# A two-expert block on one core: residual rows stored to the output in token order, finished rows added there by an indirect transfer, 16 bytes per token sorted

### What is the reference?

```python
x = x + ga * mixer(layernorm(x) * (1 + ca) + sa)          # the residual rows
h = layernorm(x) * (1 + cb) + sb
logits  = h @ w_router.T                                  # two experts
top     = argmax(softmax(logits)); weight = max(softmax(logits))
expert  = square(leaky(h @ w_fc[top].T)) @ w_proj[top].T  # hidden size 2048
x = x + gb * weight * expert                              # gb: one row of 512 per sequence
```

### What was edited?

Each sequence's residual rows are stored to the output by a plain transfer from SyncE, in token order. Only four numbers per token (weight, token, sequence, a pad) are scattered to the sorted buffer, and SyncE reads them back for all units by plain transfers. GpSimd gathers all 17 blocks of gate rows, each into a buffer of its own: eight as soon as the last weights are split, nine when the slice before the last is done. VectorE multiplies by weight and gate only; GpSimd's scatter of a finished block adds it to the output's row. The transfers of SyncE stand in a new order.

```diff
-ROW = DM + 8
+META = 4
-GRING = 8
...
-        gb_row = [at(f"gb_row{o}", [P, DM], F32, o_wlo + o * DM * 4) for o in range(GRING)]
+        EARLY = CHB // (DM * 4)
+        gb_row = [at(f"gb_row{n}", [P, DM], F32, (o_raw if n < 2 * EARLY else o_wlo - 2 * CHB) + n * DM * 4) for n in range(NSUB)]
...
-        res = at("res", [P, 2, TJ, ROW], F32, o_whi + CHB)
+        res = at("res", [P, 2, TJ, DM], F32, o_whi + CHB)
...
+        meta = const("meta", [P, 2, TJ, META])
+        sorted_meta = const("sorted_meta", [P, NSUB, META])
...
+            def store_residuals(b):
+                sp.wait_ge(s_x2, TJ * (b + 1))
+                sp.dma_start(out[L * b:L * b + L].rearrange("(j p) d -> p j d", p=P), res[:, b % 2]).then_inc(s_x2o[b], 16)
...
+            for i in range(2):
+                sp.wait_ge(s_sc2[i], SC2_TOTAL[i])
+            for u in range(NU):
+                sp.dma_start(sorted_meta[:, FIRST[u]:FIRST[u] + UNITS[u], :],
+                             meta_dram[bass.ds(start_row[u], P * UNITS[u]), :].rearrange("(s p) c -> p s c", p=P)).then_inc(s_mt, 16)
...
                 for j in range(TJ):
-                    pool.indirect_dma_start(out=res_dram, out_offset=bass.IndirectOffsetOnAxis(ap=posI[:, b % 2, j:j + 1], axis=0),
-                                            in_=res[:, b % 2, j, :], in_offset=None).then_inc(s_sc2[b % 2], 16)
+                    pool.indirect_dma_start(out=meta_dram, out_offset=bass.IndirectOffsetOnAxis(ap=posI[:, b % 2, j:j + 1], axis=0),
+                                            in_=meta[:, b % 2, j, :], in_offset=None).then_inc(s_sc2[b % 2], 16)
...
             pool.wait_ge(s_whi, CH * NHB)
             pool.wait_ge(s_wlo, CH * NHB)
-            for n in range(CHB // (ROW * 4)):
-                gather_residual(n)
-            for n in range(NSUB - 2, NSUB):
-                gather_residual(n)
+            for n in range(EARLY):
+                gather_gb(n)
 
             pool.wait_ge(s_yy, NSUB * (NHB - 1))
-            for n in range(CHB // (ROW * 4), NSUB - 2):
-                gather_residual(n)
-            for n in range(GRING):
+            for n in range(EARLY, NSUB):
                 gather_gb(n)
-
+            for b in range(NB):
+                pool.wait_ge(s_x2o[b], 16)
             for n in range(NSUB):
                 pool.wait_ge(s_or, n + 1)
-                pool.indirect_dma_start(out=out, out_offset=bass.IndirectOffsetOnAxis(
-                                            ap=res_row[n][:, DM + 1:DM + 2].bitcast(I32), axis=0),
-                                        in_=acc[:, n, :], in_offset=None, bounds_check=TOK - 1,
-                                        oob_is_err=False).then_inc(s_out, 16)
-                if n + GRING < NSUB:
-                    gather_gb(n + GRING)
+                pool.indirect_dma_start(out=out, out_offset=bass.IndirectOffsetOnAxis(ap=sorted_meta[:, n, 1:2].bitcast(I32), axis=0),
+                                        in_=acc[:, n, :], in_offset=None, bounds_check=TOK - 1, oob_is_err=False,
+                                        compute_op=ALU.add).then_inc(s_out, 16)
...
             def finish_rows(u):
-                rows = range(FIRST[u], FIRST[u] + UNITS[u])
-                for n in rows:
+                if u == 0:
+                    dve.wait_ge(s_mt, 16 * NU)
+                for n in range(FIRST[u], FIRST[u] + UNITS[u]):
                     dve.wait_ge(s_yu, NSUB * (NHB - 1) + n + 1)
-                    dve.wait_ge(s_rr[n], 16)
-                    dve.wait_ge(s_gr[n % GRING], 16 * (n // GRING + 1))
-                    dve.scalar_tensor_tensor(acc[:, n, :], acc[:, n, :], res_row[n][:, DM:DM + 1], gb_row[n % GRING][:, :], ALU.mult,
-                                             ALU.mult).then_inc(s_fin, 1)
-                for n in rows:
-                    dve.wait_ge(s_fin, n + 1)
-                    dve.tensor_tensor(acc[:, n, :], acc[:, n, :], res_row[n][:, 0:DM], ALU.add).then_inc(s_or, 1)
+                    dve.wait_ge(s_gr[n], 16)
+                    dve.scalar_tensor_tensor(acc[:, n, :], acc[:, n, :], sorted_meta[:, n, 0:1], gb_row[n][:, :], ALU.mult,
+                                             ALU.mult).then_inc(s_or, 1)
```

More of the change, by code:

```diff
@@ L97, in build @@
         o_raw, o_whi = 0, CHB
-        o_wlo = o_whi + CHB + 2 * TJ * ROW * 4
+        o_wlo = o_whi + 2 * CHB
         o_xs = o_wlo + 2 * CHB
@@ L165, in build @@
         colidx = const("colidx", [P, P])
-        gap = const("gap", [P, ROW])
+        gap = const("gap", [P, META])
         wdb = const("wdb", [P, KT, P])
@@ L235, in build @@
         pickI = const("pickI", [P, NU + 1], I32)
-        rowI = const("rowI", [P, NSUB], I32)
-        row15 = const("row15", [P, ROW])
-        res_row = [at(f"res_row{n}", [P, ROW], F32, o_raw + n * ROW * 4) for n in range(2 * CHB // (ROW * 4))] + [row15, gap]
+        meta = const("meta", [P, 2, TJ, META])
+        sorted_meta = const("sorted_meta", [P, NSUB, META])
         bank = [psum(f"bank{i}") for i in range(8)]
@@ L250, in build @@
         wd_dram = nc.dram_tensor("router_rows", [NB, DM], F32, kind="Internal").ap()
-        res_dram = nc.dram_tensor("sorted_residuals", [ROWS, ROW], F32, kind="Internal").ap()
+        meta_dram = nc.dram_tensor("sorted_rows", [ROWS, META], F32, kind="Internal").ap()
         s_c = sem("c_landed")
@@ L262, in build @@
         s_raw = [sem("raw_fc_landed"), sem("raw_proj_landed")]
-        s_rr = [sem(f"res_row_landed{n}") for n in range(NSUB)]
-        s_sc2 = [sem(f"residuals_scattered{i}") for i in range(2)]
+        s_mt = sem("sorted_meta_landed")
+        s_x2o = [sem(f"residuals_stored{b}") for b in range(NB)]
+        s_sc2 = [sem(f"meta_scattered{i}") for i in range(2)]
         SC2_TOTAL = (16 * (NB // 2 * TJ + 1), 16 * NB // 2 * TJ)
-        s_gr = [sem(f"gb_row_landed{o}") for o in range(GRING)]
+        s_gr = [sem(f"gb_row_landed{n}") for n in range(NSUB)]
         s_out = sem("out_scattered")
@@ L334, in build @@
         s_unit = sem("units_assigned")
-        s_idx = sem("unit_rows_ready")
         s_dve = sem("dve_steps")
@@ L349, in build @@
         s_yu = sem("y_used")
-        s_fin = sem("final_steps")
         s_or = sem("out_row_ready")
@@ L403, in _, with load_raw @@
             load_x(3)
-            store_rows(gb_dram, 2)
-            for i in range(2):
[L407 to L412, removed]
+            def store_residuals(b):
+                sp.wait_ge(s_x2, TJ * (b + 1))
+                sp.dma_start(out[L * b:L * b + L].rearrange("(j p) d -> p j d", p=P), res[:, b % 2]).then_inc(s_x2o[b], 16)
+            def load_raw(hb, i):
+                sp.dma_start(raw[:, 4 * i:4 * i + 4], wffn[hb, :, 4 * i:4 * i + 4]).then_inc(s_raw[i], 16)
+            store_residuals(0)
+            sp.wait_ge(s_zT, KT * 3)
+            load_raw(0, 0)
+            store_rows(gb_dram, 2)
+            store_residuals(1)
+            sp.wait_ge(s_zT, KT * 4)
+            load_raw(0, 1)
+            store_residuals(2)
+            sp.wait_ge(s_whi, 4)
+            sp.wait_ge(s_wlo, 4)
+            load_raw(1, 0)
+            store_residuals(3)
+            sp.wait_ge(s_whi, 8)
+            sp.wait_ge(s_wlo, 8)
+            load_raw(1, 1)
+            sp.wait_ge(s_unit, 2)
+            start_row = [sp.value_load(startI[0:1, u:u + 1], min_val=0, max_val=ROWS - P * UNITS[u]) for u in range(NU)]
+            for i in range(2):
+                sp.wait_ge(s_sc2[i], SC2_TOTAL[i])
+            for u in range(NU):
+                sp.dma_start(sorted_meta[:, FIRST[u]:FIRST[u] + UNITS[u], :],
+                             meta_dram[bass.ds(start_row[u], P * UNITS[u]), :].rearrange("(s p) c -> p s c", p=P)).then_inc(s_mt, 16)
             with sp.Fori(2, NHB) as hb:
@@ L431, in _ @@
                                pattern=[[1, P]], channel_multiplier=-1).then_inc(s_const, 1)
-            pool.iota(gap[:, DM + 1:DM + 2].bitcast(I32), pattern=[[0, 1]], base=NO_TOKEN,
+            pool.iota(gap[:, 1:2].bitcast(I32), pattern=[[0, 1]], base=NO_TOKEN,
                       channel_multiplier=0).then_inc(s_const, 1)
-            pool.memset(res[:, :, :, DM:ROW], 0.0).then_inc(s_pad, 1)
+            pool.memset(meta[:, :, :, :], 0.0).then_inc(s_pad, 1)
             for u in range(NU):
@@ L449, in _ @@
                 wait(pool, s_sc2[b % 2], 16 * TJ * (b // 2))
-                pool.tensor_copy(res[:, b % 2, :, DM + 1:DM + 3].bitcast(I32), tokbat[:, TJ * b:TJ * b + TJ, :]).then_inc(s_tid, 1)
+                pool.tensor_copy(meta[:, b % 2, :, 1:3].bitcast(I32), tokbat[:, TJ * b:TJ * b + TJ, :]).then_inc(s_tid, 1)
                 pool.wait_ge(s_pos, b + 1)
@@ L454, in _ @@
                 for j in range(TJ):
-                    pool.indirect_dma_start(out=res_dram, out_offset=bass.IndirectOffsetOnAxis(ap=posI[:, b % 2, j:j + 1], axis=0),
-                                            in_=res[:, b % 2, j, :], in_offset=None).then_inc(s_sc2[b % 2], 16)
```

(38 more changed lines are left out.)

### What did one profiled run look like?

How to read it: one execution, slowest core, us unless ns; L and a number is a source line. 1 busy time by engine, 2 the same in 40 slices (tenths; PEclk the granted TensorE clock), 3 DMA queues, 4 the chain that set the end, 5 groups by cost and what they waited for, 6 DMA issues and landing times.

```text
span 621.7 us, 8158 instructions
## 1 busy us (share of the span) xinstructions
PE 532.1 (86%) x2419; PEld 423.6 (68%) x2419; DVE 356.2 (57%) x774; ACT 263.6 (42%) x519; POOL 150.3 (24%) x157
## 2 busy tenths in 40 slices
PE   4999989497723999999999999999999999953950
PEld 4956655353523889889889789889789889832840
DVE  3378949778957855445445445445445445321990
ACT  3345163866773744444434334434434434301210
POOL 1000003030203113113113113113023023774484
PEclk9999889699865999999999999999999999975885
DMA  8822101050402220120120120220210200674242
GB/s 314 364 67 70 67 2 69 2 187 18 137 1 87 70 69 15 57 69 17 54 69 18 56 67 4 69 67 5 70 36 34 69 1 3 173 196 161 84 137 101
DMA packets 11786, 49.01 MB, mean 79 GB/s; under 512 B 2655, under 2 KB 2703, under 8 KB 8400
## 3 DMA queue, kind: packets, MB, share of 16 engines
q1 hardware_dynamic: 6288, 30.46, 14.0%
q0 software_dynamic: 5440, 17.71, 8.8%
HBM read 39.42 MB, written 9.01 MB: 78 GB/s over the span
## 4 chain that ended last, share of the span: by engine, by line
PE 74%; DVE 9%; ACT 6%; issue 6%; DMA 1%; ACTq 1%; POOL 1%; DVEq 1%; SPq 0%; POOLq 0%
PE bank L896 30%; PE bank L922 29%; PE bank L720 3%; ACT XSfull L597 2%; PE bank L755 2%; PE bank L776 2%; PE bank L748 2%; PE bank L761 2%; DVE xc L1023 1%; ACT XSfull L601 1%; PE bank L795 1%; DMA wm<-wmod 1%; PE bank L799 1%; DVE acc L1349 1%; ACT z L518 1%
## 5 line engine op out<-in xcount | busy, mean ns | idle before, releaser
L445 POOL TENSOR_TENSOR Wlo<-raw,Whi x56 | 71.1, 1291 | 258.2 <-ACT Whi L684 258.2
L896 PE MATMUL bank<-XShi,Whi 128*128 x320 | 116.5, 364 | 14.8 <-issue 14.8
L896 PE MATMUL bank<-XShi,Wlo 128*128 x320 | 116.0, 363 | 0.0
L896 PE MATMUL bank<-XSlo,Whi 128*128 x320 | 116.0, 362 | 0.0
L1341 DVE TENSOR_TENSOR acc<-acc,bank 128x512 f32<-128x512 f32 x119 | 80.6, 687 | 60.2 <-PE bank L922 59.4
L1325 DVE TENSOR_TENSOR twice_h<-twice_h,bank 128x512 f32<-128x512 f32 (+2 forms) x80 | 48.4, 607 | 115.5 <-ACT twice_h L669 110.8
L922 PE MATMUL bank<-Whi,ahi 128*128 128x512 f32 x272 | 107.2, 394 | 7.5 <-issue 4.9
L922 PE MATMUL bank<-Whi,alo 128*128 128x512 f32 x272 | 107.7, 396 | 6.4 <-issue 6.4
L922 PE MATMUL bank<-Wlo,ahi 128*128 128x512 f32 x272 | 107.4, 395 | 6.3 <-issue 6.3
L678 ACT ACTIVATE ahi<-twice_h 128x512 fp32r<-128x512 f32 (+2 forms) x80 | 45.4, 568 | 117.6 <-PE bank L922 110.4
L669 ACT ACTIVATE twice_h<-bank 128x512 f32<-128x512 f32 (+2 forms) x80 | 42.5, 532 | 122.8 <-PE bank L896 92.7
(11 more groups left out here) (170 smaller groups left out, 606.5 us busy)
## 6 DMA issues: line engine op xcount, KB each, us to landing
raw<-wffn SPq DMA_DIRECT2D x16, 1024.0 KB, 5.1
wm<-wmod SPq DMA_DIRECT2D x6, 1024.0 KB, 13.4
x_in<-x SPq DMA_DIRECT2D x4, 1024.0 KB, 8.5
ga_bc<-ga_rows SPq DMA_DIRECT2D x4, 256.0 KB, 3.7
bc<-router_rows SPq DMA_DIRECT2D x4, 256.0 KB, 3.6
wx_sb<-wx SPq DMA_DIRECT2D x1, 514.0 KB, 8.1
win_sb<-win SPq DMA_DIRECT2D x1, 256.0 KB, 8.2
wout_sb<-wout SPq DMA_DIRECT2D x1, 256.0 KB, 8.9
```

Source lines behind the costliest of these rows:

```text
L445: pool.tensor_tensor(Wlo[:, hb % 2, c, :], raw[:, c, :], Whi[:, hb % 2, c, :].bitcast(F32), ALU.subtract).then_inc(s_wlo, 1)
L896: mm = pe.matmul(hP[(par + u) % 2][m][:, c0:c1], W[wp][:, par, 2 * e + k // 2, o:o + P], XS[xp][:, k, bass.ds(start_row[u] + c0, c1 - c0)] ...
```

### How fast was the old version?

| | |
|---|---|
| time, median of 3 (lowest to highest) | 629.08 us (624.62 to 631.6) |
| the profiled execution: its own time, and its span | 623.4 us, 621.7 us |
| busy share of the span: TensorE, VectorE, ScalarE, GpSimd | 86%, 57%, 42%, 24% |
| granted TensorE clock, mean | 0.916 |
| chain that ended last: TensorE, VectorE, ScalarE, issue | 74%, 9%, 6%, 6% |
| moved by DMA queues of software / of hardware | 17.71 MB / 30.46 MB |

### Faster or slower?

Change in run time: -3.8%.

The changed kernel takes 604.67 us in the median of four runs (602.08 to 607.99), the kernel before 629.51 us in four: a ratio of 0.9619, with a 95% interval from 0.9538 to 0.970. The profiled execution took 607.99 us, its span is 606.3 us.

The account below looks back on a forecast made before the run. The prediction took the last slice to lose the time: TensorE's stall, then VectorE's finishing and GpSimd's last scatters. Its sum was 629 - 20 - 5 - 7 + 3 = 600 us, range 580 to 619.

Parts of the forecast that it names:

- The stall, 20 us of it taken away: TensorE in the last slice, 548.7 to 573.7 us: 20 of 24.9 us go, as transfers over it shrink to three scatters.
- The reason given, the load of the transfers: Last slice: TensorE's slow issue of products, 24.9 us, put down to the load of indirect transfers, not a data wait.
- The gate rows land before VectorE asks: Last slice: gate gathers start at 529.2 us without 17 residual gathers ahead, so VectorE's wait of 9.78 us should go.
- The additions, 5 us: VectorE's finishing at the end: residual adds of two units, 2.41 and 2.19 us, leave the chain, 5 us won.
- GpSimd's backlog, 7 us won: End of the kernel: scatters no longer alternate with gathers, so GpSimd has less left to do behind VectorE, 7 us won.
- 3 us lost by slower landing of what is added: Output scatters at the end: adding must read the output's rows besides writing them, allowed 3 us more landing.
- The way to slower that was named: Adding transfers take four times as long, 17 drain singly from 550 to near 640 us; slower by over 1%: 0.07.

### Why the prediction came close, and where its steps missed

Forecast were 600 us, 580 to 619; measured were 604.67 us against 629.51.

The main cause of the gain is that GpSimd issues fewer gathers in one run in the last slice, so that TensorE stalls for less time. Before the change it issues 25 in one run there, and TensorE, with its data ready, gives out one product every 1.4 or 2.8 us; two lots of 24 products take 33.1 us, where they need 10.9. The change leaves 17 gathers in the run, and the two lots take 19.2 us: that is 14.0 of the 20.8 us by which the ends of the two traces, from these lots on, differ. With nine gathers of unused rows added to the changed kernel, and the gate rows as early as in it, the two lots took 30.1 us and the kernel 617.19; with the same 17 gathers split up, eight first and the rest between the scatters, they took 10.9 us and the kernel 597.57.

- **The stall, 20 us of it taken away: mis-sized, measured 14.0.** The prediction left some 5 us of a stall of 24.9, for three scatters that stay. But 17 gathers in a row still hold TensorE, for 8.3 us in this trace, 4.4 of them before the first scatter; what counts is the length of the run.
- **The reason given, the load of the transfers: wrong as it was put.** With a quarter of the bytes per gathered row the two lots took 18.5 us, inside the 16.4 to 20.3 us of the four kernels with 17 gathers in a run. With the residual gathers of the kernel before cut from 2,080 to 32 bytes a row it took 628.17 us, 0.9971 of before (0.9929 to 1.0013). And with the 17 gathers of the changed kernel split up, TensorE was busy for all of 21 us with the DMA engines 73% busy, where they were 67% busy in the long stall and 79% in the short one. It is the number of gathers in a run, not the bytes and not the load.
- **The gate rows land before VectorE asks: held, but it is not where the time came from.** VectorE's wait of 9.78 us is gone; with nine more gathers it stays gone, and TensorE's stall returns all the same. Before, this wait lay under the stall.
- **The additions, 5 us: near, 4.5 to 8.0 by the way of measuring.** Put back on VectorE they cost 5.7 us in the median (610.37 us) and 8.0 us in the trace, from the stalled lots to the end. Between before and changed the stretch from the fourth unit's first product to VectorE's last row is 7.0 us shorter; 2.5 of them are 24 products that took 7.93 us after the long stall and take 5.44 us after the short one, as the granted clock had sunk to 0.66 in the long stall. That leaves 4.5 us.
- **GpSimd's backlog, 7 us won, and 3 us lost by slower landing of what is added: both mis-sized; measured, the two cancel.** With the scatter writing instead of adding, the end after VectorE's last row is 10.4 us long, against 15.1 before: the backlog was worth 4.7 us. With adding it is 15.4: adding costs 5.0 us there. Some 3.3 of them are not landing but GpSimd's own time, 1.55 instead of 0.98 us for one such scatter, with four waiting at the end instead of three; 1.6 pass after the last scatter. The way to slower that was named, adding transfers four times as slow and an end near 640 us, did not come about.

So the traces give 14.0 + 7.0 + 4.7 - 5.0 = 20.7 us, where the sum had 20 + 5 + 7 - 3 = 29. The medians are 24.8 us apart; the other 4 us lie outside these stretches, most likely in the first 60 us of an execution, which vary by some 5 us in either kernel. That the median came so near to the forecast is in part luck: without these 4 us, which no step had, it would be 8.7 us off instead of 4.7.

What in a run of gathers holds TensorE stays open. Bytes, the load of the DMA engines and late data are excluded, and no code was loaded in the long stall, where nothing but GpSimd's transfers moved. As every gather has 128 rows, the number of gathers and that of rows are not told apart. The trace also shows ScalarE waiting for signals of TensorE, 19.8 us at the longest before and 8.7 after; whether the products come late because signals come late, or both come from something that GpSimd's gathers occupy, was not tried.

### What carries over to other kernels?

Where an engine stands with its data ready and the profile calls it "issue", look at what GpSimd issues at that time, and count its indirect gathers in a row before counting their bytes. Split a long run of them, or spread it between other work: here the same 17 gathers in another order were worth a further 7 us (597.57 against 604.67; from the stalled lots to the end of the trace 53.6 us against 60.4). An adding scatter saves VectorE its additions, and takes a good half more of GpSimd's time per block (1.55 us against 0.98); where GpSimd's scatters end the kernel, count both.

### What did the runs show of the hardware that was not expected?

- A run of 25 or 26 gathers of 128 rows on GpSimd, one each 1.25 us, cost TensorE 19 to 22 us; 17 cost 5.5 to 9.4 us, of 512 or 2,048 bytes a row alike; eight with a break of 2.1 us behind them cost nothing that shows.
- Gathers, four in a row at most, and adding scatters in turn, without a pause over 0.8 us, cost TensorE nothing: it was busy for 21 of 21 us, and a lot of 24 products took its 5.44 us, with the DMA engines 73% busy at 153 GB/s. With a run of 17 gathers of a quarter of the bytes they were 70% busy at 85 GB/s, and TensorE stalled.
- An indirect scatter with adding keeps GpSimd 1.55 us in the median, one without 0.98 us, for the same 128 rows of 2 KB.
